# A graph layer with its edges gathered in three column groups instead of four, K in the second one

### What does this kernel compute?

```python
xn = _layernorm(x)                                   # x: 3125 x 256, f32
support = xn @ W                                     # 256 x 256
gnn = segment_sum(support[src] * edge_weight[:, None], dst, 3125)    # 53,125 edges
q, k, v = split(xn @ Wqkv)                           # 8 heads of 32
q = softmax(q, over the head's 32) * SCALE
k = softmax(k, over the nodes)
context = einsum('bhnd,bhne->bhde', k, v)
mix = layernorm(einsum('bhde,bhnd->bhne', context, q) @ Wout) * gamma
x = x + gnn + mix
x = x + moe(layernorm(x))                            # 8 experts, top 2, hidden 682
```

### Which lines change?

The 425 columns are cut into three groups of 98, 147 and 180 in place of 82, 106, 114 and 123. With the padding of each tile's edges to chunks of 128, the groups have 120, 168 and 200 chunks (488) in place of 104, 128, 136 and 144 (512), so the gather has 61 turns in place of 64, with the groups' bounds at turns 15 and 36 (before 13, 29 and 46). Group 1 is placed in turns 0 to 12, group 2 in turns 15 to 32; before, groups 1 to 3 were placed in turns 0 to 10, 13 to 26 and 29 to 42. K begins in turn 16 (before 28), V in turn 34 (before 44), Q in turn 41 (before 51). Buffers are moved to make room, the zeroing of `context_sb` comes in turn 16, and the loading of experts 2 to 4 waits for `mixw_psum` in place of `ctx_ready`.

```diff
-    GC = (82, 106, 114, 123)
+    GC = (98, 147, 180)
-    KR = (24, 14, 14, 14)
+    KR = (24, 14, 14)
-    KTURNS = (None, (TO[0], TO[1] - 2), (TO[1], TO[2] - 2), (TO[2], TO[3] - 3))
-    RANK_AT = (None, None, tuple(range(2, 12, 2)), tuple(range(TO[1] + 1, TO[2] - 2, 3)))
-    A_K, A_V = TO[2] - 1, TO[3] - 2
+    KTURNS = (None, (TO[0], TO[1] - 2), (TO[1], TO[2] - 3))
+    RANK_AT = (None, None, tuple(range(3, 13, 2)))
+    A_K, A_V = TO[1] + 1, TO[2] - 2
...
-            return eq_chunks[:, at * NMAX:at * NMAX + n * N_g].rearrange("p (k n) -> p k n", n=N_g)
+            at = at * (GN[0] if b < EARLY else NMAX)
+            return eq_chunks[:, at:at + n * N_g].rearrange("p (k n) -> p k n", n=N_g)
...
-        row_in = [carve(D, P) for _ in range(4)]
+        row_in = [eq_chunks[:, KH * KB * NMAX - (k + 1) * D:KH * KB * NMAX - k * D] for k in range(4)]
...
+        kmax = carve(T // GB * D, P).rearrange("p (r d) -> p r d", d=D)
+        kall = carve(D, P)
+        kmaxb = carve(DC * P).rearrange("p (c n) -> p c n", c=DC)
+        context_sb = carve(DC * L).rearrange("p (c n) -> p c n", c=DC)
+        ctxT = carve(DC * L).rearrange("p (c n) -> p c n", c=DC)
         assert at[0] <= ranked_end
...
+        mix_w = arena[:, at[0] - DC * D:at[0]].rearrange("p (c n) -> p c n", c=DC)
...
-        B_PLACE, B_RANK, B_CONST = 2, (0, 0, 6, 6), 7
+        B_PLACE, B_RANK, B_CONST = 2, (0, 0, 6), 7
...
-            sp.wait_ge(ctx_ready, 1)
+            sp.wait_ge(mixw_psum, 1)
             load_expert(2)
...
-            steps.mark(v.memset(context_sb, 0.0))
...
+                if u == A_K:
+                    v.memset(context_sb, 0.0).then_inc(context_zeroed, 1)
...
                     if u == A_MASK and k == 2:
                         dve.wait_ge(ctx_ready, 1)
+                        dve.wait_ge(context_zeroed, 1)
```

More of the change, by code:

```diff
@@ L114, in pair_at @@
         return i if k in (1, 5) and 0 <= i < PAIRS else None
-    assert all(len(RANK_AT[g]) == 5 for g in range(2, NG)) and RANK_AT[3][-1] < A_K
+    assert all(len(RANK_AT[g]) == 5 for g in range(2, NG)) and RANK_AT[2][-1] < A_K
     assert max(len(mixed_in(u)) for u in range(TURNS)) <= 3 and sum(len(mixed_in(u)) for u in range(TURNS)) == PAIRS
@@ L185, in gps_layer_program @@
         zeros = carve(512)
-        row_in = [carve(D, P) for _ in range(4)]
+        row_in = [eq_chunks[:, KH * KB * NMAX - (k + 1) * D:KH * KB * NMAX - k * D] for k in range(4)]
+        assert EARLY_RING * KE * GN[0] + 4 * D <= KH * KB * NMAX
         early_end = at[0]
@@ L194, in gps_layer_program @@
         V4 = V.rearrange("p (t c n) -> p t c n", c=DC, n=L + 1)
+        mix_w = arena[:, at[0] - DC * D:at[0]].rearrange("p (c n) -> p c n", c=DC)
+        assert at[0] - DC * D >= 5 * EB
         Q = carve(T * D, P)
@@ L199, in gps_layer_program @@
         gamma_sb = carve(D, P)
[L200 to L205, removed]
         WORK = max(DC * L + H + 2 * HC * L + 2 * D, 7 * T * XP + 4 * T + 8 * P, 3 * NCH)
@@ L301, in by_tile @@
             return a[:, 0:T * GC[g]].rearrange("p (t c) -> p t c", t=T)
-        B_PLACE, B_RANK, B_CONST = 2, (0, 0, 6, 6), 7
+        B_PLACE, B_RANK, B_CONST = 2, (0, 0, 6), 7
         numbers_ps = ps[:, B_CONST, 512 - NMAX:512]
[L305 to L308, removed]
+        tiles_ps = ps[0:P, B_CONST, 128:128 + T]
+        zero_ps = ps[0:P, B_CONST, 160:161]
+        base_ps = ps[0:P, B_CONST, 192:192 + T]
+        assert 192 + T <= 512 - NMAX
         def slot_ps(n):
@@ L375, in gps_layer_program @@
         ctx_masked = sem("ctx_masked")
+        context_zeroed = sem("context_zeroed")
         ctxT_ready = sem("ctxT_ready")
```

### What does the profiler show before the change?

How to read it: one execution, slowest core, us unless ns; L and a number is a source line. 1 busy time by engine, 2 the same in 40 slices (tenths; PEclk the granted TensorE clock), 3 DMA queues, 4 the chain that set the end, 5 groups by cost and what they waited for, 6 DMA issues and landing times.

```text
span 1332.3 us, 18888 instructions
## 1 busy us (share of the span) xinstructions
PE 1121.9 (84%) x4902; PEld 870.9 (65%) x4903; DVE 761.6 (57%) x1416; ACT 568.2 (43%) x1634; POOL 678.4 (51%) x774
## 2 busy tenths in 40 slices
PE   0888688868878999698777756599999999999996
PEld 0786566647646887587655446467777777777774
DVE  7796879887886888845597785712222222222221
ACT  1846687668865888633243212011111211211121
POOL 0006777677777777777774610623333333333332
PEclk9997899988998999899899975799999999999998
DMA  6202334533355333354735358011122121112221
GB/s 159 78 24 83 104 107 94 102 107 107 96 96 115 107 106 104 103 110 130 279 105 197 87 117 297 9 24 32 31 32 35 33 34 31 31 31 31 33 34 20
DMA packets 46797, 115.12 MB, mean 86 GB/s; under 512 B 11588, under 2 KB 20152, under 8 KB 46603
## 3 DMA queue, kind: packets, MB, share of 16 engines
q0 software_dynamic: 35328, 81.83, 27.1%
q1 hardware_dynamic: 10690, 30.73, 6.9%
q10 hardware_dynamic: 710, 1.75, 0.6%
HBM read 97.20 MB, written 17.07 MB: 86 GB/s over the span
## 4 chain that ended last, share of the span: by engine, by line
PE 62%; DVE 20%; issue 8%; ACT 4%; DMA 2%; POOL 2%; DVEq 1%; POOLq 0%; ACTq 0%
PE ps L1111 20%; PE ps L1126 11%; PE ps L924 10%; PE ps L889 7%; DVE state L1520 5%; PE ps L930 3%; PE ps L1119 3%; DVE arena L1329 2%; PE ps L1073 1%; PE ps L873 1%; DVE arena L1193 1%; PE ps L987 1%; DMA state<-support_table,work 1%; ACT state L689 1%; DVE arena L1327 1%
## 5 line engine op out<-in xcount | busy, mean ns | idle before, releaser
L568 POOL DMA_INDIRECT state<-support_table,work x512 | 488.9, 955 | 278.3 <-issue 106.9
L924 PE MATMUL ps<-state 128*125 128x256 f32 x1024 | 308.2, 408 | 83.4 <-DVE state L1520 40.2
L924 PEld LDWEIGHTS ps<-state 128*125 128x125 f32 x1024 | 188.5, 197 | 161.4 <-issue 80.7
L1520 DVE TENSOR_TENSOR state<-state,ps 125x256 f32 x512 | 213.8, 418 | 125.7 <-PE ps L924 80.8
L1111 PE MATMUL ps<-arena,work 128*128 x896 | 269.4, 453 | 0.8 <-ACT work L630 0.7
L889 PE MATMUL ps<-arena 125*128 125x272 f32 (+3 forms) x850 | 232.1, 397 | 7.5 <-ACT arena L673 4.0
L1111 PEld LDWEIGHTS ps<-arena,work 128*128 128x128 f32 x896 | 166.7, 191 | 79.2 <-issue 3.7
L1619 DVE TENSOR_TENSOR work<-ps,work 128x682 f32<-128x682 f32 x56 | 48.6, 869 | 284.0 <-ACT work L808 284.0
L689 ACT ACTIVATE state<-state,work 128x125 f32<-128x125 f32 x512 | 163.6, 386 | 111.1 <-DVE state L1376 111.0
L670 ACT ACTIVATE arena<-arena 125x136 f32<-125x136 f32 (+3 forms) x425 | 159.5, 391 | 104.4 <-DVE arena L1329 104.1
L889 PEld LDWEIGHTS ps<-arena 125*128 125x128 f32 x850 | 165.4, 198 | 36.3 <-issue 10.2
(11 more groups left out here) (210 smaller groups left out, 986.0 us busy)
## 6 DMA issues: line engine op xcount, KB each, us to landing
arena<-in_w_up SPq DMA_DIRECT2D x32, 341.0 KB, 7.1
state<-support_table,work POOLq DMA_INDIRECT x512, 2.8
arena<-in_w_down SPq DMA_DIRECT2D x16, 384.0 KB, 9.1
support_table<-state SPq DMA_DIRECT2D x5, 560.0 KB
x_out<-state SPq DMA_DIRECT2D x1, 2800.0 KB
norm_table<-state SPq DMA_DIRECT2D x5, 560.0 KB
state<-in_x SPq DMA_DIRECT2D x3, 560.0 KB
state<-in_x ACTq DMA_DIRECT2D x2, 560.0 KB
```

Source lines behind the costliest of these rows:

```text
L568: pool.indirect_dma_start(out=gbuf[:, n % RG, :], out_offset=None, in_=support_table, in_offset=bass.IndirectOffsetOnAxis(ap=gidx[:, n:n + ...
L924: pe.matmul(slot_ps(n), onehot[:, n % RG, :], gbuf[:, n % RG, :], start=True, stop=True)\
L1520: v.tensor_tensor(a, a, slot_ps(n), ALU.add).then_inc(chunk_added, 1)
```

### How fast was the old version?

| | us |
|---|---|
| three runs | 1332.89, 1333.39, 1335.2 |
| profiled execution, its own time | 1334.08 |
| its span in the trace | 1332.3 |
| PE busy | 1121.9 (84%) |
| DVE busy | 761.6 (57%) |
| POOL busy | 678.4 (51%) |
| ACT busy | 568.2 (43%) |
| first gather / last gather issued | 105.75 / 769.7 |

### What was expected?

POOL paces the gather at 10 us a turn, but wider placement was expected to make ScalarE, and likewise TensorE, slower. -30 + 26 + 28 + 14 = +38 us gave 1370 us, range 1338 to 1395.

### What happened to the run time?

Slower: a run takes 2.0% more time than it did.

| | before | after |
|---|---|---|
| device time, median, us | 1334.3 (4 runs) | 1360.77 (4 runs) |
| ratio after / before, 95% interval | | 1.0203 (1.019 to 1.0216) |
| span of the profiled execution, us | 1332.3 | 1363.0 |
| first gather issued, us | 105.75 | 121.7 |
| last gather issued, us | 769.7 | 799.3 |

What follows compares the result with a forecast made beforehand.

Steps and rivals of the forecast that it cites:

- POOL's saving, -30 us: In the gather, 24 chunks fewer at 1.25 us each would save 30 us, if POOL stayed the slowest engine.
- ScalarE as the engine that sets both placing stretches: In the second and third groups' placing, ScalarE's two activations per column would take longer than POOL's pace.
- 170 us where POOL offers 150: Second group: ScalarE's 147 columns at 0.86 us, 13 turns of row weights and the lift, before the decode.
- 217 against 180: Third group: ScalarE's 180 columns at 0.91 us, 18 turns at 2.6 and 7 for K copies, against POOL's 180 us.
- TensorE, named beside it with 12 us a turn: Turns with K and placement: 3.5 us for chunks, 6.8 for ten 400-wide columns, 1.7 for K, 12 us a turn.
- The second group's placing, +26 us: Cost of the second group's placing beyond POOL's pace, with the ring of 16 chunks as slack: +26 us.
- longer ranking operations: In the second group, VectorE was said to add longer ranking operations; no separate size was given.
- The third group's placing, +28 us: Cost of the third group's placing beyond POOL's pace, with the ring of 16 chunks as slack: +28 us.
- the ring: Ring of 16 gathered chunks, counted as slack in both placing terms; in the opposite case it helps absorb ScalarE's excess, giving 1317 us.
- The part before the gather, +14 us: Before the gather, two more and wider VectorE placement batches and a longer select would cost about 14 us.
- The tail, put at nothing: After the placing, attention's tail and the experts were said to keep their work, adding nothing to the sum.

### Why was the prediction right in its outcome and wrong in part of its reason?

The forecast was slower, 1370 us, as the sum -30 + 26 + 28 + 14 = +38; measured were 1360.77 us against 1334.3, +26.5 us (in the profiled spans +30.7). The main cause of the slowdown: the work of placing and ranking, in fewer and wider groups, no longer fits beside POOL's 10 us a turn (a turn is eight gathered chunks). The excess over that pace in the turns that place the next group rose from 8.0 to 47.7 us, and the gather started 15.9 us later; 24 chunks fewer gave back only 30 us. Of the 47.7 us, 31.3 lie in the second group's placing, where 29.5 go when VectorE's long ranking passes for the third group are left out, and 16.4 in the third group's, where TensorE is full.

**POOL's saving, -30 us: right.** With the long ranking passes for the third group left out and TensorE placing only the edge numbers, 120 chunks took 150.4 us and the next 152 took 190.0, 1.25 us a chunk.

**ScalarE as the engine that sets both placing stretches: wrong.** This is the step that failed. It multiplied the mean duration of an activation by the count and came to 170 us where POOL offers 150, and 217 against 180. With 327 of those activations left out the kernel took 1361.5 us, against 1360.77 with them, and the stretches gained 2.9 and 0.0 us. The durations overlap. In the timeline of the kernel after, 168-wide activations last 0.42 us each and begin 0.33 us apart:

```profile
187.22 0.42 ACT L673 ACTIVATE arena<-arena 125x168 f32<-125x168 f32 x1
187.55 0.42 ACT L676 ACTIVATE arena<-arena 125x168 f32<-125x168 f32 x1
187.88 0.42 ACT L673 ACTIVATE arena<-arena 125x168 f32<-125x168 f32 x1
```

A K turn, one in which TensorE also projects K, has 20 such activations; by the prediction's prices ScalarE needs about 12.2 us for it. Taking 0.09 us off each of the 20 leaves 10.4 us (the row weights' 0.32 us was already a start-to-start figure), and the trace has ScalarE busy 10.2 us a turn (112.26 in eleven). That is above POOL's 10, but below TensorE's 11.93. The Trainium skill states this on the page "ScalarE: Activation LUTs", section "What ACT_TABLE_LOAD costs": back-to-back activations overlap by about 93 ns. The trace agrees with 0.09 us. The kernel before had shown it: between 420 and 540 us the busy times of ScalarE's two payment groups, added up alone, and of the row weights make 43.6 + 43.6 + 32.9 = 120 us, while the engine, which counts an overlap once, was busy 53.7 + 49.7 = 103 us.

**TensorE, named beside it with 12 us a turn: right.** Eleven K turns took 131.2 us, 11.93 each, with TensorE busy in all of it. Halving the width of the placing matmuls brought the third group's placing to 190.1 us for 152 chunks (206.4 before that edit) and the whole to 1333.52 us, 27.2 us less. Halving the K projections brought 10.6 us. Of that stretch's 16.4 us excess, half of the placing's width is enough to remove all; half of K removes 9.9. The page "Perfetto Trace Analysis", section "Identifying the Most-Contended Engine", of the Trainium skill warns that matmul busy time is a poor measure of the distance from the roofline and prefers MFU (the share of the peak arithmetic rate) and the weight loads' busy share. In the eleven turns the weight loads were busy 90.9 of 131.2 us and the matmuls all of it. What told that nothing was left at that width was the matmuls' busy time, confirmed by the run with half of it.

**The second group's placing, +26 us: the size nearly right by luck, the cause not.** It measured 31.3 us above POOL's pace. ScalarE's 170 us against 150 would have made 20 of the 26 us, and that cost was not there: without ScalarE's second activation per column the stretch gained 2.9 us. The prediction gave "longer ranking operations" one sentence and no price. Without the third group's mask, scan, select and reduce on VectorE (about 29 us) the stretch fell from 181.3 to 151.8 us, with TensorE's and ScalarE's work unchanged; with the 9.5 us scan done twice it grew by 9.9 us.

How a pass comes to cost that much is read from the traces. During the scan VectorE adds no chunk and makes no table for over 10 us, and TensorE and ScalarE then stand still (11.0 and 9.2 us in the timeline). When TensorE goes on, its granted clock is 0.50 for the next 6 us, against 1.00 before. And little is regained afterwards: with eleven columns a turn on 168-wide tables, turns with neither a ranking pass nor ScalarE's part of the ranking advance in 9.2 to 10.5 us, where POOL allows 10. In the kernel before, comparable turns took 8.2 to 8.5 us, and POOL never waited for the scan of 6.1 us: that stretch lay only 5.2 us above POOL's pace. The clock alone is not what changed between the kernels: TensorE worked 28 us at half clock in this stretch both before and after. Without the ranking passes it was 13 us, so the low clock is a part of what they cost; no run separates that part from the wait. Halving the width of TensorE's matmuls gave 8.4 us here; the first two such turns fell from 10.1 and 10.0 us to 9.2 and 9.5.

**The third group's placing, +28 us: too large.** It measured 16.4 us. TensorE's 12 us a turn was right, but POOL, with its lead of 16 chunks in the ring, still issued this group's first nine turns at 10 us each and slowed to 11.9 us only in its eleventh. The kernel before also had 8.0 us of excess in its placing turns already, which the sum had left out. The 16.4 in place of 28 and the 8.0 make -20 us against the forecast; the second group (+5), the start (+2), the tail (+4) and the end (+1) take part of that back, which leads from +38 to the +31 of the profiled spans.

**The part before the gather, +14 us: right, 15.9 measured.** VectorE makes nine full batches of tables where it made seven after the select, at 1.22 + 1.15 + 1.16 = 3.53 us in place of 3.26; that is 9 us, and the rest lies in the longer scan and select ahead of them. TensorE's wider placing matmuls run beside it, and halving their width gave 2.8 us. That the wider tables set this part is read from the trace; no run took them away alone.

**The tail, put at nothing: 4.1 us.** Of these, 3.7 lie in its first 24 chunks, directly behind the third group's placing: they took 33.8 us, 30.0 in the kernel before, 32.4 with half of the K projections and 30.0 with the placing matmuls at half width. The last placing turns are uneven (13.8 and 14.6 us between VectorE's operations, at half width too). My reading is that the ring absorbs them only where TensorE's full turns have not used up POOL's lead. In the last eight turns POOL keeps its 10 us, though TensorE's granted clock was 0.57 between 740 and 811 us. The 1.1 us behind the last gather stays open.

### What carries over to other kernels?

Fewer, larger groups save padding, but in a one-hot placement every column is worked over at the group's width. Here the product of columns and matmul width grew by 31% (98 x 240 + 147 x 336 + 180 x 400 against 82 x 208 + 106 x 256 + 114 x 272 + 123 x 288), TensorE's busy time on it from 232.1 to 284.4 us, and two of the groups had to be placed in 31 turns where three had 39. Price such a stage on every engine per turn against the pace setter, from start-to-start distances or an engine's busy time in a stretch, not from mean durations times counts. A long operation on an engine that others wait for was nearly free where the turns between left slack to catch up (a 6.1 us scan in the kernel before) and was paid in full where they did not (9.9 us for a second 9.5 us scan), although the engine was busy only 147 of 181 us.

### What did the runs show of the hardware?

A gather of 128 rows of 1 KB lands in 2.8 us (median) as long as its rows are spread. Where nearly all indices of the last group were, by the kernel's code, the same row, it took ten times as long. Rows of the gather's line in the run without the long ranking passes, first over the real indices, then over the others:

```profile
L572 POOL DMA_INDIRECT state<-support_table,work x272: 940/946/1158, 121.9 to 479.3; - x136
...
DMA to landing us min/median/max: 2.6/2.8/9.8
```

```profile
L572 POOL DMA_INDIRECT state<-support_table,work x134: 940/944/953, 599.5 to 849.9; - x134
...
DMA to landing us min/median/max: 25.1/28.5/31.5
```

POOL's own 0.944 to 0.946 us for the issue is the same in both. In a stretch of the second kind, with expert weights loading, the 16 DMA engines were busy throughout; in a later one no weights were loading, and the gathers alone kept them as full. Rows by stretch of the two; then, of the second, the landing times and the gathers' queue (packets, MB, share of the 16 engines):

```profile
650.00:760.00 110.00, 75.58 (x276) 50.45 (x276) 67.35 (x117) 27.91 (x74) 53.75 (x57) 0.83 1.00 131
830.00:852.00 22.00, 15.20 (x27) 6.26 (x26) 6.67 (x14) 2.42 (x8) 12.41 (x14) 0.50 0.99 77
```

```profile
DMA to landing us min/median/max: 25.1/25.6/25.9
...
q0 software_dynamic: 620, 1.69, 99.2%
```

So the weights are not the cause: the gathers moved 77 GB/s by themselves with a share of 0.99, where the stretch with spread rows moved 102 GB/s with a share of 0.41. The other way round, in the kernel after, with weights loading between 600 and 700 us and spread rows, the 68 gathers landed in 3.0 us (median). That it is the repeated row, and not something else in those indices, was not tested by a run of its own.
